# Embedding tower: dense features that arrive transposed, other orders at both ends, and a one-hot chunk per table made by ScalarE in turn 0

**Trace summary.** One profiled execution on the slowest core, in us unless ns is written; L12 is line 12 of the kernel. 1 busy time (PEld: TensorE's weight loads), 2 busy tenths in 40 slices (PEclk: granted clock), 3 DMA queues, 4 the chain that ended last, 5 costly groups with the idle time before them and its releaser, 6 DMA issues.

```text
span 362.3 us, 14646 instructions
## 1 busy us (share of the span) xinstructions
PE 325.4 (90%) x6352; PEld 302.8 (84%) x6352; DVE 270.1 (75%) x783; ACT 180.2 (50%) x295; POOL 247.1 (68%) x264
## 2 busy tenths in 40 slices
PE   0677799979899999999999999999999999997675
PEld 0666688868799999998999999998999899996575
DVE  3999989987997678876976878876885978814221
ACT  2456548553545544454556453563546454555214
POOL 3777777777777777777777777777777777774000
PEclk9999999999999999999999999999999999999999
DMA  7998534465335633182336432383226433341220
GB/s 210 268 265 198 153 97 126 130 209 152 103 82 168 164 104 81 55 265 74 95 80 190 143 104 81 107 217 99 69 78 205 130 104 69 141 105 37 70 74 0
DMA packets 34057, 46.26 MB, mean 128 GB/s; under 512 B 20360, under 2 KB 23560, under 8 KB 33993
## 3 DMA queue, kind: packets, MB, share of 16 engines
q1 hardware_dynamic: 24890, 28.31, 27.4%
q0 software_dynamic: 8192, 16.79, 16.9%
q10 hardware_dynamic: 911, 0.22, 0.3%
HBM read 38.21 MB, written 7.09 MB: 125 GB/s over the span
## 4 chain that ended last, share of the span: by engine, by line
PE 70%; DVE 16%; DMA 6%; SPq 4%; ACT 2%; issue 2%; DVEq 0%; ACTq 0%
PE select_ps L649 34%; PE gram_ps L678 12%; DVE onehot L522 10%; PE mlp_ps L693 8%; PE turn_ps L664 7%; PE mlp_ps L705 5%; DVE tab_lo L497 3%; PE mlp_ps L695 2%; SPq L270 2%; SPq L258 2%; DMA xt<-in_tbl 2%; DMA half_dram<-gram_sb 2%; DMA z_dram<-gram_sb 1%; DVE w1z_lo L508 1%; PE gram_ps L795 1%
## 5 line engine op out<-in xcount | busy, mean ns | idle before, releaser
L352 POOL DMA_INDIRECT rows_sb<-in_tbl,idx x256 | 246.2, 962 | 82.8 <-issue 74.4
L522 DVE TENSOR_SCALAR onehot<-ids_sb,row_ids_f 125x256 fp32r<-125x256 int32 x640 | 199.6, 383 | 18.6 <-DMA ids_sb<-in_ids_cols 17.4
L649 PE MATMUL select_ps<-onehot,tab_hi 125*128 125x256 f32 x640 | 165.5, 296 | 22.1 <-DVE tab_lo L497 10.5
L649 PE MATMUL select_ps<-onehot,tab_lo 125*128 125x256 f32 x640 | 158.0, 284 | 0.0
L649 PEld LDWEIGHTS select_ps<-onehot,tab_hi 125*128 125x128 f32 x640 | 122.7, 192 | 28.9 <-issue 23.1
L649 PEld LDWEIGHTS select_ps<-onehot,tab_lo 125*128 125x128 f32 x640 | 123.1, 192 | 0.0
L391 ACT COPY xt<-turn_ps 128x512 f32<-128x512 f32 (+1 forms) x80 | 87.3, 1091 | 26.2 <-PE turn_ps L664 25.3
L380 ACT COPY xt<-select_ps 128x256 f32<-128x256 f32 x50 | 33.8, 695 | 54.8 <-PE select_ps L649 42.2
L678 PEld LDWEIGHTS gram_ps<-xt 128*27 128x27 f32 x4096 | 44.7, 104 | 17.9 <-issue 10.4
L678 PE MATMUL gram_ps<-xt 128*27 128x27 f32 x4096 | 53.8, 192 | 6.2 <-issue 3.5
L534 DVE COPY gram_sb<-gram_ps 128x432 f32<-128x432 f32 x32 | 19.3, 604 | 39.6 <-PE gram_ps L678 39.5
(11 more groups left out here) (82 smaller groups left out, 262.6 us busy)
## 6 DMA issues: line engine op xcount, KB each, us to landing
ids_sb<-in_ids_cols SPq DMA_DIRECT2D x24, 384.0 KB
z_dram<-gram_sb SPq DMA_DIRECT2D x7, 864.0 KB, 4.4
rows_sb<-in_tbl,idx POOLq DMA_INDIRECT x256
xt<-in_tbl SPq DMA_DIRECT2D x8, 448.0 KB
late<-z_dram SPq DMA_DIRECT2D x84, 26.0 KB
rows_sb<-in_dense SPq DMA_DIRECT2D x16, 64.0 KB
ids_sb<-in_ids_cols SPq DMA_DIRECT2D x8, 128.0 KB
late<-in_w SPq DMA_DIRECT2D x4, 256.0 KB
```

Of the source, the lines that this page charges most:

```text
L352: gp.indirect_dma_start(out=rows_sb[:, h % 2, f, :], out_offset=None, in_=gathered_tables[f - 1], in_offset=bass.IndirectOffsetOnAxis(ap=i ...
L522: ins = dve.tensor_scalar(onehot[:, (c0 + c) % RING, :], ids_sb[0:VP, n % 2, k % IDS_PART, :], row_ids_f[:, int(k == NS - 1), r:r + 1], No ...
L649: mm = pe.matmul(select_ps[:, s % 2, 0:COLS], tab[:, VAT[k] + r, :], onehot[:, (c0 + c) % RING, :], start=(r == 0 and tab is tab_hi), stop ...
```

**Timings so far.**

| what | value |
|---|---|
| time, median of 3 | 367.56 us (366.95 to 368.07) |
| profiled execution, its time and its span | 364.05 us, 362.3 us |
| PE (TensorE) busy | 325.4 us, 90% of the span |
| DVE (VectorE) busy | 270.1 us, 75% |
| POOL (GpSimd) busy | 247.1 us, 68% |
| ACT (ScalarE) busy | 180.2 us, 50% |
| chain that ended last, by engine | PE 70%, DVE 16%, DMA 6%, SPq 4%, ACT 2%, issue 2% |

**Computes.**

```python
e = jnp.stack([tbl_f[ids[:, f]] for f in range(26)], axis=1)       # (2048, 26, 128)
combined = jnp.concatenate([dense[:, None, :], e], axis=1)          # 27 features of 128
inter = jnp.einsum('bfd,bgd->bfg', combined, combined)[:, iu, ju]   # pairs above the diagonal: 351
h = jnp.concatenate([dense, inter, dense], axis=1)                  # 607 columns
h = jnp.maximum(h @ W_top1 + b_top1, 0.0)                           # 512
h = jnp.maximum(h @ W_top2 + b_top2, 0.0)                           # 256
y = h @ W_top3                                                      # (2048, 1)
```

**Patch.** The host passes the dense features transposed; they are no longer rows to be transposed with the gathered ones, but are loaded 256 columns a turn into `x_sb`, copied by VectorE into column 0 of `xt` (`place_x`), and split from `x_sb` one turn later than before. The gathered tables form four groups of four per half (before: three tables with the dense rows, three groups of four, and one table alone); only the last half keeps its last table as a group of its own. At the start SyncE sends the list of indices first, then the ids of one table, then table 0. In turn 0 ScalarE makes the eighth one-hot chunk of each table, as relu(1 - |id - row|). At the end layer 2 of turn 6 stands between the last products, ScalarE issues the write of the last half, and a turn's results leave in one DMA instead of four.

```diff
+        x_sb = sb("x_sb", [P, 2, COLS])
+        distance = sb("distance", [VP, 2, COLS])
...
-            def load_dense(h):
-                if h >= 2:
-                    sp.wait_ge(turned, (h - 2) * GROUPS + 1)
-                sp.dma_start(rows_sb[:, h % 2, 0, :], dense[h * P:(h + 1) * P, :]).then_inc(dense_in[h % 2], DMA)
+            def load_x(i):
+                if i >= 2:
+                    sp.wait_ge(x_split, 2 * (i - 1))
+                sp.dma_start(x_sb[:, i % 2, :], dense_t[:, i * COLS:(i + 1) * COLS]).then_inc(x_in[i % 2], DMA)
...
-                    for j in range(NJ):
-                        sp.dma_start(out_last[i, j:j + 1], y_sb[j * QUAD:j * QUAD + 1, :]).then_inc(y_out, DMA)
-
-            load_ids(0, 0)
+                    sp.dma_start(out_last[i], rows).then_inc(y_out, DMA)
+
+            sp.dma_start(idx[:, :, :], idx_in_order).then_inc(idx_in, DMA)
+            sp.dma_start(ids_sb[:, 0, 0:1, :], ids_cols[0:1, 0:1, :].to_broadcast([P, 1, COLS])).then_inc(ids_first, DMA)
             load_table(0)
+            sp.dma_start(ids_sb[:, 0, 1:IDS_PART, :],
+                         ids_cols[0:1, 1:IDS_PART, :].to_broadcast([P, IDS_PART - 1, COLS])).then_inc(ids_in[0], DMA)
             load_table(1)
-            load_dense(0)
             load_table(2)
             load_ids(0, 1)
+            load_x(0)
             load_table(3)
-            load_dense(1)
...
+            def onehot_of_last_rows(k):
+                n, r = k // IDS_PART, VC[k] - 1
...
+                act.activation(distance[:, k % 2, :], ids_sb[0:VP, n % 2, k % IDS_PART, :], ACT.Abs,
+                               bias=row_ids_neg[:, r:r + 1]).then_inc(distance_ready, 1)
+                free = units_to_free(unit(0, k, 1))
+                if free:
+                    act.wait_ge(onehot_used, free)
+                act.wait_ge(distance_ready, k + 1)
+                act.activation(onehot[:, (ENDS[unit(0, k, 1)] - 1) % RING, :], distance[:, k % 2, :], ACT.Relu,
+                               scale=-1.0, bias=one[:, :]).then_inc(onehot_by_act, 1)
...
                     copy_selected(i, k)
+                    if i == 0 and k + 2 < NS:
+                        onehot_of_last_rows(k + 2)
                     if i == 0 and k + STAGES < NS:
                         split_hi(k + STAGES)
...
-                    for c in range(C2):
-                        layer2(i - 1, c)
+                    layer2(i - 1, 0)
+                    act.wait_ge(gram_copied, 4 * TURNS)
+                    act.dma_start(half_dram[1], gram_half[:, 1, :, :]).then_inc(half_out[1], DMA)
+                    layer2(i - 1, 1)
                     result(i - 1)
...
-            act.dma_start(idx[:, :, :], idx_in_order).then_inc(idx_in, DMA)
-            for k in range(STAGES):
+            onehot_of_last_rows(0)
+            split_hi(0)
+            onehot_of_last_rows(1)
+            for k in range(1, STAGES):
                 split_hi(k)
...
-                    for c in range(VC[k] // 2):
+                    for c in range(VC[k] // 2 - int(i == 0 and h == 1)):
...
+            def place_x(i):
+                dve.wait_ge(x_in[i % 2], (i // 2 + 1) * DMA)
+                if i:
+                    dve.wait_ge(gram_ready, 4 * i - 2)
+                    if i == 1:
+                        dve.wait_ge(lo_ready, NS)
+                for a in range(2):
+                    dve.tensor_copy(xt[:, (2 * i + a) % SLOTS, :, 0], x_sb[:, i % 2, a * P:(a + 1) * P]
+                                    ).then_inc(x_placed, 1)
...
-                split_x(2 * i)
+                    split_x(i - 1)
                 if i < LAST:
                     make_onehot(i + 1, 0)
                     make_onehot(i + 1, 1)
-                copy_gram(2 * i, 0)
-                split_x(2 * i + 1)
                 if i:
                     split_z(i - 1)
+                copy_gram(2 * i, 0)
...
-                    if i and k in (1, 2):
-                        turn_rows(2 * i - 1, k + 2)
+                    if i and k == 1:
+                        turn_rows(2 * i - 1, 3)
...
-                    if 4 <= k < 9:
-                        turn_rows(2 * i, k - 4)
+                    if 5 <= k < 9:
+                        turn_rows(2 * i, k - 5)
...
             grams(2 * LAST + 1, 0, 0)
             grams(2 * LAST + 1, 0, 1)
+            layer2(LAST - 1, 0)
             grams(2 * LAST + 1, 1, 0)
             grams(2 * LAST + 1, 1, 1)
-            for m in range(C2):
-                layer2(LAST - 1, m)
+            layer2(LAST - 1, 1)
```

More of the change, by code:

```diff
@@ L43, in pair_order, with build_dlrm @@
     return blocks, pairs
-def build_dlrm(nc, dense, idx_in_order, ids_cols, gathered_tables, selected_tables, w1, b1, w2, b2, w3, out):
-    B, D = dense.shape
+def build_dlrm(nc, dense_t, idx_in_order, ids_cols, gathered_tables, selected_tables, w1, b1, w2, b2, w3, out):
+    D, B = dense_t.shape
     NG, NS = len(gathered_tables), len(selected_tables)
@@ L56, in build_dlrm @@
     HALVES = 2 * TURNS
-    GROUPS = -(-R // GROUP)
+    GROUPS = NG // GROUP
     QT = 2 * QUAD
@@ L74, in build_dlrm, with tables_of, groups @@
     NPART = len(PARTS)
-    assert NPART == 4 and GROUPS == 5
+    assert NPART == 4 and NG == GROUPS * GROUP and GROUPS == 4
+    def tables_of(h, g):
+        if h == HALVES - 1 and g >= GROUPS - 1:
+            return (NG - GROUP, NG - 1) if g == GROUPS - 1 else (NG - 1, NG)
+        return g * GROUP, (g + 1) * GROUP
+    def groups(h):
+        return GROUPS + 1 if h == HALVES - 1 else GROUPS
     runs, at = [], 0
@@ L109, in build_dlrm @@
         row_ids_f = sb("row_ids_f", [VP, 2, max(VC)])
+        row_ids_neg = sb("row_ids_neg", [VP, max(VC)])
+        distance = sb("distance", [VP, 2, COLS])
+        one = sb("one", [VP, 1])
         late = sb("late", [P, ZC + 2 + C2, COLS])
@@ L123, in build_dlrm @@
         z_lo = sb("z_lo", [ZP, ZC, COLS], F32R)
-        x_hi = sb("x_hi", [P, 2, COLS], F32R)
-        x_lo = sb("x_lo", [P, 2, COLS], F32R)
+        x_hi = sb("x_hi", [P, COLS], F32R)
+        x_lo = sb("x_lo", [P, COLS], F32R)
         w1z_hi = sb("w1z_hi", [ZP, ZC, C1, P], F32R)
@@ L156, in build_dlrm @@
         gram_cleared = sem("gram_cleared")
-        dense_in = [sem(f"dense_in{a}") for a in range(2)]
+        x_in = [sem(f"x_in{s}") for s in range(2)]
+        x_placed = sem("x_placed")
+        ids_first = sem("ids_first")
         ids_in = [sem(f"ids_in{s}") for s in range(2)]
-        gathered = [[sem(f"gathered{a}_{g}") for g in range(GROUPS)] for a in range(2)]
+        gathered = [[sem(f"gathered{a}_{g}") for g in range(GROUPS + a)] for a in range(2)]
         onehot_ready = sem("onehot_ready")
         onehot_used = sem("onehot_used")
+        distance_ready = sem("distance_ready")
+        onehot_by_act = sem("onehot_by_act")
+        row_ids_neg_ready = sem("row_ids_neg_ready")
         selected_copied = sem("selected_copied")
@@ L185, in build_dlrm, with in_order, as_z @@
         out_last = out.rearrange("(i t n) o -> i t (n o)", t=NJ, n=QT)
-        def x_halves(x, i):
-            order = "d (a j q) -> d a j q" if i == LAST else "d (j a q) -> d a j q"
-            return x[:, i % 2, :].rearrange(order, j=NJ, a=2)
+        def in_order(x, i):
+            return x if i == LAST else x.rearrange("d (a j q) -> d j a q", a=2, j=NJ)
+        def as_z(x, i):
+            return x if i == LAST else x.rearrange("d (j a q) -> d j a q", a=2, j=NJ)
         def by_unit(ap, c):
@@ L228, in load_ids @@
                     sp.wait_ge(onehot_ready, unit(pi, PARTS[pn][1], 0))
+                    if pi == 0:
+                        sp.wait_ge(onehot_by_act, PARTS[pn][1])
                 sp.dma_start(ids_sb[:, n % 2, 0:k1 - k0, :],
@@ L276, in store_y @@
             def store_y(i):
+                rows = y_sb[0:P:QUAD, :]
                 if i < LAST:
                     sp.wait_ge(mlp_copied, (i + 1) * U)
-                    for j in range(NJ):
-                        sp.dma_start(out_turn[i, j], y_sb[j * QUAD:j * QUAD + 1, :].rearrange("o (a q) -> o a q", a=2)
-                                     ).then_inc(y_out, DMA)
+                    sp.dma_start(out_turn[i], rows.rearrange("j (a q) -> j a q", a=2)).then_inc(y_out, DMA)
                 else:
                     sp.wait_ge(last_copied, U)
-                    for j in range(NJ):
-                        sp.dma_start(out_last[i, j:j + 1], y_sb[j * QUAD:j * QUAD + 1, :]).then_inc(y_out, DMA)
-            load_ids(0, 0)
+                    sp.dma_start(out_last[i], rows).then_inc(y_out, DMA)
+            sp.dma_start(idx[:, :, :], idx_in_order).then_inc(idx_in, DMA)
+            sp.dma_start(ids_sb[:, 0, 0:1, :], ids_cols[0:1, 0:1, :].to_broadcast([P, 1, COLS])).then_inc(ids_first, DMA)
             load_table(0)
+            sp.dma_start(ids_sb[:, 0, 1:IDS_PART, :],
+                         ids_cols[0:1, 1:IDS_PART, :].to_broadcast([P, IDS_PART - 1, COLS])).then_inc(ids_in[0], DMA)
             load_table(1)
```

(91 more changed lines are left out.)

18 lines of the change are left out of this document (7 added, 11 removed).

**Effect.** Change in run time: +0.52%.

The changed kernel takes 368.88 us (median of 20), the kernel before beside it 366.85 us (median of 20): a ratio of 1.0052, 95% interval 1.003 to 1.0075. It is half a per cent slower. The profiled execution took 368.05 us, its span is 366.3 us; before these were 364.05 and 362.3 us, so that pair of traces is further apart than the medians.

A forecast was written before the change was run, and what follows sets the result against it. VectorE was to bound the kernel until about 95 us, then TensorE from turn 2, with GpSimd almost as tight. Start, chunks and transposes counted 5.5 us, the tail 1.5: 7 us saved, 360.5 us, range 357.0 to 364.5.

The forecast's parts named there:

- GpSimd gains about 3 us: Start: index list sent first lands near 3.5 us, not 5.06, so the gathers gain about 3 us.
- one per 1.25 us: Gathers, 6.68 to 330.7 us: GpSimd issues one every 1.25 us, 32 a turn, almost as tightly as TensorE runs.
- some 1.5 us sooner than 7.92 us: Start: with 256 KB less ahead of table 0, its cast comes some 1.5 us sooner than 7.92.
- Nine or ten chunks of 0.32 us leave VectorE, about 3 us.: Turn 0: VectorE sheds about 3 us of one-hot chunks; ScalarE's two 0.45 us passes per table fit into 3.4 us.
- VectorE setting the pace: Until about 95 us: turn 0's chain alternates eight 0.32 us chunks with a 1.19 us subtraction per table.
- The missing one-table groups: TensorE: one-table transpose groups of about 0.2 us each go, 0.4 us a turn, some 2.5 us over the full turns.
- The tail: End: one store issue instead of four at about 0.4 us each, layer 2 filling part of a 2.05 us hole; about 1.5 us.
- The danger that was named: Turn 0: two 1.28 us function loads make ScalarE 5.2 us per table; turn 0 grows 15 us, about 376 us in all.

**Why the prediction was wrong.**

The main cause of the measured outcome: taking an eighth comparison off VectorE in turn 0 shortened its cycle per table from 3.74 to 3.31 us, and with that its subtractions hold up one of GpSimd's gathers for nine of the ten tables. The first 32 gathers take 47.17 us instead of 41.90. The gathers follow one another to the end of the kernel, never more than 0.32 us apart, so the 5.3 us are never made up, and later gathers lose another 0.9: the last ends at 333.44 us instead of 330.68, in spite of a start 3.40 us sooner. It is shown by putting a useless comparison back on VectorE, with all else as changed: cycle 3.75 us, first 32 gathers 42.13 us, last gather at 328.84 us, time 363.58 us against the changed kernel's 368.88. The other way round, with the eighth chunk made by nobody from table 2 on, VectorE at 3.31 us and ScalarE free of the work, the first 32 gathers took 46.07 us and the kernel 366.35 us; with that chunk made by VectorE and ScalarE free, 41.79 and 363.6 us.

The Trainium skill, page "SBUF — State Buffer", section "Who interferes with whom", says that VectorE and GpSimd share one pair of ports, that a VectorE instruction with two SBUF inputs contends with a GpSimd instruction that reads SBUF, and that the later one waits. The trace agrees: the subtraction has two SBUF inputs, the gather reads its indices from SBUF, and one that starts 0.27 us into the subtraction takes 1.75 us, not 0.94. Two things go beyond the page. It infers that such a subtraction does not hold up the making of a DMA's descriptors; here the issuing of a gather is held, and no run tells whether at the reading of its indices or at the making of its descriptors. And a gather that began 0.02 us after the start of a subtraction still took 0.94 us. The measurements decide.

Point by point:

- "GpSimd gains about 3 us" from the indices being sent first. The start was right (3.28 us against 6.68). The step that failed is that the gathers would go on at one per 1.25 us whatever VectorE does. I took GpSimd for a clock that only its start could shift. What was read as a steady pace was a pace in step with VectorE: three gathers of 1.25 us per table cycle of 3.74 us. With the first loads put back and the rest as changed the kernel took 371.18 us, its last gather 3.07 us later: the early start is worth what was forecast at the gathers, and is outweighed.
- Table 0 was to be cast some 1.5 us sooner than 7.92 us, since 256 KB less stood ahead of it. It was cast at 8.14 us. With all eight chunks on VectorE, and so nothing ahead of this cast on ScalarE, it was cast at 8.07 us, when the table had landed. Why the table lands no sooner is open.
- "Nine or ten chunks of 0.32 us leave VectorE, about 3 us." They left, but turn 0 got back only about 1 us: its first products were copied at 50.70 us, with all eight chunks on VectorE at 51.52, with the useless comparison at 51.76. Against the kernel before (49.09) it even ended later. The prediction had VectorE setting the pace, and before the change it did; after it the chain of waits in turn 0 runs through the loads of tables, 12.54 us for table 3, 6.78 us for a later one and 5.65 us for the last. The mean busy share of the DMA engines over the first 45 us was 0.90, before 0.84. The last table was cast at 38.54 us, before at 34.94, and then ScalarE's queue of casts, copies and chunks ran without a gap to 47.6 us, on the chain of waits too. Even with all eight chunks on VectorE the last table came only at 37.62 us. Why the tables come later than in the one trace of before is open: putting the order of the first loads back brought table 3 only to 18.06 us, against 15.67.
- The missing one-table groups were sized at 0.4 us a turn. From the result of turn 0 to that of turn 2 the changed kernel takes 207.70 - 129.34 = 78.36 us, before 206.73 - 126.41 = 80.32: about 1 us a turn, more than twice the forecast; how much of it is due to the groups was not tried. But a turn of TensorE is then 39.2 us, shorter than the 40 us of 32 gathers, so it runs up against them: from turn 2 to turn 5 the changed kernel takes 328.80 - 207.70 = 121.10 us, 40.4 a turn (before: 327.26 - 206.73 = 120.53). With the gathers in step, the useless comparison in place, it takes 325.43 - 208.01 = 117.42 us.
- The tail was to give 1.5 us. From the end of the last gather to the end of the span it took 32.9 us instead of 31.6. One store instead of four saved 0.4 us from the last copy to the end (2.23 us against 2.6), not 1.2: the four issues had taken 1.13 us together, the one takes 0.54. Layer 2 did fill the hole between the last products (0.54 us of idle time instead of 2.05), but the idle time came back in front of the last chunks, 2.90 us instead of 1.47, for what they wait for is the copy and the trip through DRAM. TensorE's granted clock was then 0.57 from 354 to 358 us, the lower of its two levels for most of it. With the end put back the idle time was 1.51 us, the clock stayed up, and the kernel took 367.63 us; the difference is not clear of the noise.
- The danger that was named, two loads of function tables per table, did not come: the trace has one load, 1.28 us. Its place did change: it now stands behind the wait for the first ids, at 5.89 us instead of 1.25.

**What to carry to other kernels.**

An engine that runs from start to end without a gap can set the end even when no one waits for it in the profile of before; look at what each change does to the length of its single instructions, not only to its start. When work is taken off an engine, its rhythm changes against the others: compare the mean duration of every group before and after, also of those that the change doesn't touch (here the gathers: 962 to 986 ns). An engine relieved in a stretch that another resource fills gives little back (here about 1 us of 3).

**What the hardware showed that was not expected.**

- A gather started inside a VectorE subtraction of two SBUF operands ended 0.80 to 0.83 us after the subtraction, wherever the gather had begun from 0.05 us to 1.0 us into it: 9.49 + 1.56 = 11.05 against 10.23 before the change, 27.20 + 1.76 = 28.96 against 28.15 after it. Comparisons with a scalar held up none in this way: in turn 0, after the first gather, none that began during them took more than 1.03 us. A gather that started within 0.02 us of the subtraction's start, or in its last 0.1 us, kept its 0.94 to 0.95 us.
- Two SBUF operands are not needed for it: a cast, with one, held a gather too, which ended 0.82 us after the cast (248.72 + 0.56 = 249.28; 248.83 + 1.27 = 250.10; timeline, after):

```profile
248.72 0.56 DVE L607 CAST z_hi<-late 117x768 fp32r<-117x768 f32 x1 [1.81 <-DMA late<-z_dram]
248.83 1.27 POOL L373 DMA_INDIRECT rows_sb<-in_tbl,idx  x1 [0.30 <-issue]
```

- The two engines fall into step by themselves if the cycles fit: at 3.75 us per table the subtractions began at most 0.02 us before every third gather, table after table, and took 1.26 to 1.27 us instead of 1.21. At 3.31 us they fell into step too, but with one gather held per table. That a held gather sets the phase of the next ones is argued from the rows, not tried by itself.
- TensorE's clock after a hole in its work: idle for 3.69 us up to 20.94 us in the changed kernel, it was granted 0.50 (1.2 GHz) from 20 to 26 us. A hole of 1.47 us before the last chunks was followed by no fall before; 2.90 us was followed by one, 2.63 us in another run was not. The length of the hole alone does not decide it: 2.02 us up to 330.18 us in the changed kernel was followed by a clock of 0.57 from 330 to 334 us, 2.05 us up to 342.30 us in the kernel before by 1.00. The kernels with the useless comparison and with all eight chunks on VectorE (363.58 and 363.6 us) have such falls too, 0.55 and 0.50 from 20 to 24 us, so these do not account for the 5.3 us.
